# Selective scan of eight batches, seven of them with both channel halves of a state in one 1024-column scan and one 1024-column product over two PSUM banks

## The chip, the cores and the metric

One core of one Trainium2 chip. The metric is the device time of one launch in microseconds (us); the median of three runs of the kernel before is 622.71 us (619.96 to 623.46). Times inside the kernel are microseconds from the start of the profiled span.

## The reference

The input x has 8 batches of 512 tokens of 128 numbers. It is normalised (layer norm) and goes through two blocks whose results are added to x:

- a Mamba block: RMS norm, a projection to 2 x 256 channels (u and z), a causal convolution of 4 taps with SiLU, projections to the step size delta and to the 16 rows B and 16 rows C, and then, for each of 256 channels and 16 states, `h[t] = exp(delta[t] * A) * h[t-1] + delta[t] * u[t] * B[t]` over the 512 tokens with h = 0 before the first one; `y[t]` is the sum over the states of `h[t] * C[t]`, plus `u[t] * D`. Then `y * silu(z)` and a projection back to 128, plus the block's input.
- a mixture of 8 experts of width 352, of which each token takes the best 2 (SiLU gate times up, then down).

## The kernel before, in words

**Batches and states.** A batch b (0 to 7) has 16 steps k, one for each state; n = 16 b + k numbers them from 0 to 127. The 256 channels lie as two halves (hf 0 and 1) of 128 partitions with 512 columns (tokens) each. For one state and one half the work is: a decay `exp(a * delta)` of 512 columns on ACT (`decay_bank` L506, written to PSUM, or `decay` L494, written to SBUF); an input `delta * u * B`, in most steps of batches 1 to 6 a POOL product (`scaled` L911, line L921), else four scaled copies on ACT (`scaled` L518, line L531) that PE transposes into PSUM (`dbu_turn` L1376); a scan of 512 columns on DVE (`scan` L1116, line L1134), in place in the PSUM bank; and a product of 512 columns with the row C (`product` L1137, line L1151) from that bank into SBUF, which PE transposes and sums over the states (`accumulate` L1406, line L1421).

**Experts.** The 4096 tokens are sorted by expert into 72 tiles of 128 slots. Tile j is worked on around one step: POOL fetches its rows (`load` L904), PE turns them (`slots_turn` L1558), ACT copies them (`slots_out` L688, L692 and L696), PE multiplies by the gate weights (`gate` L1575) and the up weights (`up` L1583), ACT makes the tanh (`gate_out` L699, L703), DVE makes two products of 384 columns (`first_product` L1174, L1178; `second_product` L1180, L1185), PE multiplies by the down weights (`down` L1566, L1572), ACT scales the result (`out_out` L705, L710). Steps 4 to 15 of batch 1, all of batches 2 to 4 and steps 0 to 11 of batch 5 have a tile. Batches 6 and 7 have none; they sum up the experts' rows and finish the output.

**The order of the work** is written out by hand, engine by engine, in a function `step(b, k)` of each queue: SP L364, ACT L575, POOL L924, DVE L1220, PE L1627. Each engine takes its instructions in that order; semaphores couple them. In a step with a tile, before the change:

- DVE: scan of half 0, first product of the tile, product of half 0, scan of half 1, second product, product of half 1. At k = 0 the gate of the batch before (`gate` L1153, two products), at k = 9 and 14 one `unit` (L1161).
- ACT: decay of half 1 of this step, `out_out` of the tile before, preparation of later batches, decay of half 0 of the next step, `gate_out` of the next tile, `slots_out` of the tile after that, more preparation. A decay waits for the product of the step before that frees its bank (`freed` L280).
- PE: `down` of the tile before, `up` of this one, `accumulate` of the step before, `gate` of the next tile, `slots_turn` of the one after that, then convolutions, projections and so on.

**Preparation of later batches on ACT** (`early` L632, `late` L645, `z_gate` L656, `logarithm` L763), batches 1 to 5: rows at k = 1; `magnitudes` and `vanishing` at k = 2 and 3; `z_gate` and `rounded` at k = 4; `corrected` at 5; `z_gate` at 6; `half_tanh` at 8 and 14; `logarithm` at 9, which changes the activation table, so that the next exponential or tanh changes it back; `projected` at 11.

**PSUM before** (L182 to L191): eight banks of 512 columns. In batches 1 to 5 the scans of half 0 have bank 0 and those of half 1 bank 1 (`bank_of` L276); in batches 0, 6 and 7 they go round banks 0, 1 and 5. Banks 2 and 3 hold the sums over the states, 4 and 5 the work of the next batches and the tiles' transposes and down products, 6 the gate products, 7 the up products.

## Time and profile before

| | before |
|---|---|
| median of three runs | 622.71 us (619.96 to 623.46) |
| span of the profiled execution | 618.6 us |
| median less span | 4.1 us |
| DVE busy | 591.5 us, 96% of the span |
| PE busy | 541.0 us, 87% |
| POOL busy | 509.0 us, 82% |
| ACT busy | 456.0 us, 74% |
| DMA traffic | 122.99 MB, mean 199 GB/s |

The page gives the span of the profiled execution, from its first to its last instruction, and no other time of it; what lies around the span is read from the runs. A row of a timeline has start, duration, engine, line and what is written and read. On DVE and ACT an instruction may start before the record of the one ahead of it ends; so the distance from start to start, and not the duration, says what an instruction takes from a full engine, and the duration says when its result is there for one that waits for it.

### The profile page before, as it was taken

What the parts mean: (1) busy time and instruction counts of PE and PEld (TensorE: products, weight loads), DVE (VectorE), ACT (ScalarE), POOL (GpSimd) and SP (SyncE); (2) the same over time, 40 slices, a digit from 0 to 9 for tenths busy, and PEclk for the clock granted to TensorE, in tenths of its full rate; (3) what the DMA queues carried; (4) which work ended last, traced back from release to release, by engine and by line L of the source; (5) the groups of instructions that cost most, each with busy time, mean ns of one, the idle gap of its engine ahead of it and who ended that gap; (6) DMA issues with size and microseconds to landing.
All of it is one profiled execution on the core that took longest, in us unless ns stands there. A gap on an engine that the chain in (4) does not pass through costs nothing.

```text
span 618.6 us, 11479 instructions
## 1 busy us (share of the span) xinstructions
PE 541.0 (87%) x3554; PEld 421.7 (68%) x3554; DVE 591.5 (96%) x852; ACT 456.0 (74%) x916; POOL 509.0 (82%) x481
## 2 busy tenths in 40 slices
PE   5899888888988998999989899899999797778887
PEld 2367666656887777878788777887787465657564
DVE  6999959999999999999999999999999998999997
ACT  1799886139866798578886698767985679968881
POOL 5697159459999999998999989999998967885684
PEclk9899878979999999999999999999999899988999
DMA  7420209724877887878768788777984455333264
GB/s 215 143 105 1 73 1 195 291 76 175 275 242 260 265 271 258 303 240 293 263 225 299 261 270 288 243 266 264 296 271 159 153 174 224 110 97 105 64 146 91
DMA packets 60893, 122.99 MB, mean 199 GB/s; under 512 B 8218, under 2 KB 41378, under 8 KB 53794
## 3 DMA queue, kind: packets, MB, share of 16 engines
q1 hardware_dynamic: 53826, 112.42, 53.6%
q0 software_dynamic: 6288, 9.52, 7.2%
q8 instruction: 29, 0.48, 0.3%
q10 hardware_dynamic: 720, 0.33, 0.3%
q14 instruction: 30, 0.25, 0.1%
HBM read 112.77 MB, written 9.47 MB: 198 GB/s over the span
## 4 chain that ended last, share of the span: by engine, by line
PE 35%; DVE 20%; ACT 15%; issue 13%; POOL 13%; DMA 3%; DVEq 0%; ACTq 0%; POOLq 0%
DVE bank L1134 8%; POOL dbu L921 8%; PE bank L1421 6%; PE bank L1572 6%; DVE h_sb L1151 6%; PE bank L1586 4%; PE bank L1455 4%; ACT dbu L531 4%; PE bank L1580 4%; ACT da L503 3%; DMA xs<-xn_rows,src 2%; PE bank L1478 2%; POOL xs L908 2%; ACT bank L515 2%; PE bank L1384 2%
## 5 line engine op out<-in xcount | busy, mean ns | idle before, releaser
L921 POOL TENSOR_TENSOR dbu<-du,xn_all 128x512 f32<-128x512 f32 x172 | 215.4, 1275 | 21.1 <-DVE bank L1134 19.7
L1134 DVE TENSOR_TENSOR_SCAN bank<-bank,dbu 128x512 f32<-128x512 f32 x170 | 207.3, 1222 | 1.5 <-POOL dbu L921 0.5
L1151 DVE TENSOR_TENSOR h_sb<-bank,xh_all 128x512 f32<-128x512 f32 x240 | 158.8, 675 | 1.2
L515 ACT ACTIVATE bank<-delta,a_sb 128x512 f32<-128x512 f32 x170 | 116.7, 688 | 47.0 <-DVE h_sb L1151 44.0
L1421 PE MATMUL bank<-id_sb,h_sb 128*128 128x128 f32 x992 | 132.5, 277 | 12.2 <-DVE h_sb L1151 10.6
L1421 PEld LDWEIGHTS bank<-id_sb,h_sb 128*128 128x128 f32 x992 | 113.6, 143 | 23.5 <-DVE h_sb L1151 17.1
L1134 DVE TENSOR_TENSOR_SCAN bank<-da,bank 128x512 f32<-128x512 f32 x82 | 96.4, 1212 | 9.5 <-PE bank L1384 8.5
L1572 PEld LDWEIGHTS bank<-wd_sb,hid 117*128 117x128 f32 (+1 forms) x432 | 54.7, 190 | 49.7 <-DVE hid L1185 26.9
L1572 PE MATMUL bank<-wd_sb,hid 117*128 117x128 f32 (+1 forms) x432 | 64.1, 284 | 18.8 <-ACT xT L692 16.5
L908 POOL DMA_INDIRECT xs<-xn_rows,src x72 | 69.8, 970 | 12.5 <-issue 9.6
L531 ACT ACTIVATE dbu<-du_t,bc_sb 128x256 f32<-128x256 f32 x164 | 69.5, 497 | 10.8 <-PE bank L1384 7.8
L1384 PE MATMUL bank<-id_sb,dbu 128*128 128x128 f32 x328 | 53.2, 287 | 16.7 <-DVE h_sb L1151 10.5
L1384 PEld LDWEIGHTS bank<-id_sb,dbu 128*128 128x128 f32 x328 | 39.4, 148 | 36.8 <-issue 28.8
L1455 PE MATMUL bank<-xhT,wk_sb 128*128 128x512 f32 x128 | 62.6, 616 | 0.7 <-ACT xhT L474 0.7
L503 ACT ACTIVATE da<-delta,a_sb 128x512 f32<-128x512 f32 x86 | 58.4, 714 | 6.3 <-DVE bank L1134 4.5
L1580 PE MATMUL bank<-xT,wgu_sb 128*118 128x128 f32 x432 | 59.2, 273 | 0.2 <-DVE ga L1178 0.2
L1586 PE MATMUL bank<-xT,wgu_sb 128*118 128x128 f32 x432 | 59.1, 272 | 0.0
L970 POOL DMA_INDIRECT xhT<-y_slots,slot x40 | 38.6, 966 | 19.2 <-issue 6.8
L703 ACT ACTIVATE th<-bank 118x384 f32<-118x384 f32 x72 | 34.7, 482 | 25.4 <-PE bank L1580 22.2
L1586 PEld LDWEIGHTS bank<-xT,wgu_sb 128*118 128x118 f32 x432 | 52.6, 181 | 0.5 <-issue 0.5
L1580 PEld LDWEIGHTS bank<-xT,wgu_sb 128*118 128x118 f32 x432 | 52.3, 182 | 0.5 <-issue 0.4
L710 ACT ACTIVATE ys<-bank,stat 128x128 f32<-128x128 f32 x72 | 26.2, 364 | 28.6 <-PE bank L1572 27.3
(197 smaller groups left out, 894.5 us busy)
## 6 DMA issues: line engine op xcount, KB each, us to landing
xh_all<-b_rows SPq DMA_DIRECT2D x30, 1024.0 KB
xn_all<-b_rows SPq DMA_DIRECT2D x25, 1024.0 KB
wgu_sb<-in_w_gu SPq DMA_DIRECT2D x72, 352.0 KB
wd_sb<-in_w_dn SPq DMA_DIRECT2D x72, 192.0 KB
y_slots<-ys SPq DMA_DIRECT2D x72, 64.0 KB
xn_rows<-xn_all SPq DMA_DIRECT2D x2, 1040.0 KB, 11.4
out<-x_sb SPq DMA_DIRECT2D x7, 256.0 KB
x_sb<-in_x SPq DMA_DIRECT2D x2, 640.0 KB, 5.9
```

What stands on the lines that cost most here:

```text
L515: nc.scalar.activation(bank_of(b, m)[:, :], delta[b % 2][:, hf, :], ACT.Exp, scale=a_sb[:, hf, k:k + 1]).then_inc(s["da_rdy"], 1)
L531: last = nc.scalar.activation(dbuT[k % 2][:, t, :], duT[:, t, :], ACT.Copy, scale=bc_sb[q][:, t, k:k + 1])
L908: nc.gpsimd.indirect_dma_start(xs[i][:, :], None, xn_rows, bass.IndirectOffsetOnAxis(ap=src[:, j:j + 1], axis=0)).then_inc(s[f"xs_in{i}"], 16)
L921: nc.gpsimd.tensor_tensor(dbu[k % 2][:, hf, :], du[b % 2][:, hf, :], b_ring[c % 2][:, k % CH, :], ALU.mult).then_inc(s["dbu_p"], 1)
L1134: nc.vector.tensor_tensor_scan(at, da_of(n)[:, hf, :] if n in IN_SBUF else at, inp, 0.0, ALU.mult, ALU.add).then_inc(s["h_rdy"], 1)
L1151: nc.vector.tensor_tensor(h_sb[k % 2][:, hf, :], bank_of(b, 2 * k + hf)[:, :], row, ALU.mult).then_inc(s["p_rdy"], 1)
L1384: last = nc.tensor.transpose(at[:, t * P:(t + 1) * P], dbuT[k % 2][:, t, hf * P:(hf + 1) * P], id_sb[:, :])
L1421: last = MM(HT[i][:, t % 2, hf * P:(hf + 1) * P], h_sb[k % 2][:, hf, t * P:(t + 1) * P], id_sb[:, :], is_transpose=True, start=(k == 0 and ...
L1455: last = MM(at[:, :], wk_sb[:, tap, hf * P:(hf + 1) * P], xhT[:, c, tap:tap + T], start=(tap == taps[0] if c == 0 else tap == 0), stop=(ta ...
L1572: last = MM(XD[:, P:P + H], hid[j % 2][0:FN[c], c * P:(c + 1) * P], wd_sb[j % NW][0:FN[c], c, :], start=(c == 0), stop=(c == NF - 1))
L1580: last = MM(GB[0:FW, c * P:(c + 1) * P], wgu_sb[j % NW][:, c * FS:c * FS + FW], xT[j % 2][:, :], start=True, stop=True)
L1586: last = MM(UB[0:FW, c * P:(c + 1) * P], wgu_sb[j % NW][:, F + c * FS:F + c * FS + FW], xT[j % 2][:, :], start=True, stop=True)
```

## The change

- **Steps of batches 1 to 7 work on both halves at once.** Decays and inputs of the two halves lie in two neighbouring banks of one PSUM tensor (or in one SBUF tile), and one scan of 1024 columns goes over both. So that half 1 begins with h = 0, delta of the first token of half 1 is set to 1e20 by a POOL memset (`restart`), after delta * u has been made of it, so that the decay there is exp(-large) = 0; a_log's exponential is kept over 1e-15 for this by one DVE instruction that takes the place of an ACT one. One product of 1024 columns, with the row C read twice, follows. Only the last product of all stays in two halves. POOL's input product of a step is one of 1024 columns, and the gate of a batch is one product of 1024. Batch 0 keeps its halves.
- **PSUM.** Four neighbouring banks (`lane`) take the scans: in batches 1 to 5 a step with odd k has banks 0 and 1, one with even k banks 1 and 2, so bank 1 is shared by neighbouring steps; in batches 6 and 7 the steps take banks 0 and 1 and banks 2 and 3 in turn. Lane 3 is the gate products' bank, whose last 128 columns take the tiles' transposes; the up products' bank takes the down products in its last 128 columns.
- **Order.** DVE: scan, product, second product of this tile, first product of the next tile. ACT (batches 1 to 5): the next step's decay into the bank that is not shared, logarithm at k = 9, `slots_out` of the next tile, `out_out`, `gate_out`, preparation, and last the next step's decay into bank 1, which waits for this step's product. PE: `slots_turn` of the next tile, `down`, `gate` of the next tile, `up`, `accumulate`, the rest. A few PE instructions that only keep the array busy (`keep`), and the combining of experts' sums in batches 6 and 7, stand at other steps or are dropped.

The core of the diff (renamed banks, semaphore counts and the like are left out):

```diff
+            def restart(b, q):
+                pool.wait_ge(s["du_rdy"], 2 * b + 2)
+                nc.gpsimd.memset(delta[q][:, 1, 0:1], FAR).then_inc(s["reset"], 1)
...
+        def start_of(n):
+            b, k = n // S, n % S
+            return (k + 1) % 2 if b < NB - 2 else 2 * ((k + 1) % 2)
+        def window(n):
+            return lane[:, start_of(n) * T:(start_of(n) + NH) * T]
+        def freed(n, hf):
+            for m in range(n - 1, -1, -1):
+                for g in (1, 0):
+                    if bank_at(m, g) == bank_at(n, hf):
+                        return made(m, g)
+            return 0
...
 # POOL, scaled
-                pool.wait_ge(s["h_rdy"], 2 * (n - 1))
-                for hf in range(NH):
-                    nc.gpsimd.tensor_tensor(dbu[k % 2][:, hf, :], du[b % 2][:, hf, :], b_ring[c % 2][:, k % CH, :],
-                                            ALU.mult).then_inc(s["dbu_p"], 1)
+                pool.wait_ge(s["h_rdy"], past(n - 2))
+                nc.gpsimd.tensor_tensor(dbu[k % 2][:, :, :], du[b % 2][:, :, :],
+                                        b_ring[c % 2][:, k % CH, :].unsqueeze(1).to_broadcast([P, NH, T]),
+                                        ALU.mult).then_inc(s["dbu_p"], 1)
...
 # DVE
+            def scan(b, k):
+                n = b * S + k
+                at = window(n)
+                dve.wait_ge(s["da_rdy"], 2 * n + 2)
...
+                nc.vector.tensor_tensor_scan(at, decays, inp, 0.0, ALU.mult, ALU.add).then_inc(s["h_rdy"], 1)
+            def product(b, k):
...
+                dve.wait_ge(s["acc_mm"], 2 * (n - 1))
+                dve.wait_ge(s["h_rdy"], past(n))
...
+                    nc.vector.tensor_tensor(h_sb[k % 2][:, :, :], halves, row.unsqueeze(1).to_broadcast([P, NH, T]),
+                                            ALU.mult).then_inc(s["p_rdy"], 1)
...
             def step(b, k):
-                j = tile(b * S + k)
-                scan(b, k, 0)
-                if b >= 6:
-                    scan(b, k, 1)
-                if j is not None:
-                    first_product(j)
-                product(b, k, 0)
-                if b < 6:
-                    scan(b, k, 1)
-                if j is not None:
-                    second_product(j)
-                product(b, k, 1)
+                here, nxt = tile(b * S + k), tile(b * S + k + 1)
+                scan(b, k)
+                product(b, k)
+                if here is not None:
+                    second_product(here)
+                if nxt is not None:
+                    first_product(nxt)
...
 # ACT, step(b, k) of batches 1 to 5
+                if k == 0:
+                    y_evac(b - 1)
                 if b < 6:
-                    decay_bank(g, 1)
+                    decay_bank(g + 1, held(g + 1))
+                    if k == LOG_AT[b]:
+                        logarithm(b + 1)
+                    if nxt is not None:
+                        slots_out(nxt)
+                    if prev is not None:
+                        out_out(prev)
+                    if nxt is not None:
+                        gate_out(nxt)
+                    early(b, k)
+                    if k in z_step(b):
+                        z_gate(b, k)
+                    late(b, k)
+                    decay_bank(g + 1, 1 - held(g + 1))
...
 # PE, step(b, k)
-                elif g in BY_PE:
-                    dbu_turn(b, k, (1,))
+                if nxt is not None:
+                    slots_turn(nxt)
                 if prev is not None:
                     down(prev)
+                if nxt is not None:
+                    gate(nxt)
                 if here is not None:
                     up(here)
...
                 if g + 1 in BY_PE:
-                    dbu_turn(b, k + 1, (0,))
+                    dbu_turn(b, k + 1)
-                if nxt is not None:
-                    gate(nxt)
-                if nn is not None:
-                    slots_turn(nn)
...
 # PE, what the tile's products wait for
             def slots_turn(j):
+                wait(pe, "ga_rdy", j)
...
             def up(j):
-                wait(pe, "hid_rdy", j)
+                wait(pe, "ys_rdy", j)
```

## Rows read from the trace of the kernel before

**Rows 1.** The page's first line.
```profile
span 618.6 us, 11479 instructions
```

**Rows 2.** Busy time by stretch, batch 3 and batch 6: PE, PEld, DVE, ACT, POOL, clock, DMA.
```profile
272.90:345.80 72.90, 67.29 (x501) 56.78 (x502) 72.64 (x101) 57.05 (x123) 69.23 (x60) 1.00 0.80 266
...
489.40:551.80 62.40, 50.20 (x311) 36.30 (x312) 59.60 (x73) 52.63 (x100) 49.09 (x47) 0.97 0.43 151
```

**Rows 3.** Timeline of DVE, a step with a tile in batch 3: start, duration.
```profile
327.33 1.22 DVE L1134 TENSOR_TENSOR_SCAN bank<-bank,dbu 128x512 f32<-128x512 f32 x1
328.46 0.54 DVE L1178 SCALAR_TENSOR_TENSOR ga<-th,bank 118x384 f32<-118x384 f32 x1
328.92 0.68 DVE L1151 TENSOR_TENSOR h_sb<-bank,xh_all 128x512 f32<-128x512 f32 x1
329.51 1.22 DVE L1134 TENSOR_TENSOR_SCAN bank<-bank,dbu 128x512 f32<-128x512 f32 x1
330.64 0.54 DVE L1185 TENSOR_TENSOR hid<-ga,bank 118x384 f32<-118x384 f32 x1
```

**Rows 4.** Timeline of DVE, a step without a tile at the end of batch 5.
```profile
477.32 1.22 DVE L1134 TENSOR_TENSOR_SCAN bank<-bank,dbu 128x512 f32<-128x512 f32 x1
478.65 0.69 DVE L1151 TENSOR_TENSOR h_sb<-bank,xh_all 128x512 f32<-128x512 f32 x1
479.26 1.22 DVE L1134 TENSOR_TENSOR_SCAN bank<-bank,dbu 128x512 f32<-128x512 f32 x1
```

**Rows 5.** Timeline of PE and of ACT in the step of rows 3.
```profile
327.43 0.27 PE L1564 MATMUL bank<-id_sb,xs 128*128 128x128 f32 x1
328.43 0.91 PE L1572 MATMUL bank<-wd_sb,hid 117*128 117x128 f32 x6 [0.73 <-ACT xT L692]
329.18 0.82 PE L1586 MATMUL bank<-xT,wgu_sb 128*118 128x128 f32 x6
329.83 1.04 PE L1421 MATMUL bank<-id_sb,h_sb 128*128 128x128 f32 x8
...
327.63 0.49 ACT L703 ACTIVATE th<-bank 118x384 f32<-118x384 f32 x1 [0.75 <-PE bank L1580]
328.02 0.27 ACT L692 ACTIVATE xT<-bank 128x128 f32<-128x128 f32 x1
...
329.38 0.37 ACT L710 ACTIVATE ys<-bank,stat 128x128 f32<-128x128 f32 x1 [0.23 <-PE bank L1572]
```

**Rows 6.** Waits, longest in total: us, times, longest.
```profile
ACT bank L515 <- DVE h_sb L1151: 44.0, 40, 7.8
```

**Rows 7.** Timeline of ACT, step 4 of batch 3.
```profile
292.56 0.59 ACT L668 ACTIVATE du_t<-bank 128x512 f32<-128x512 f32 x1
293.04 0.60 ACT L669 ACTIVATE zs_sb<-bank 128x512 f32<-128x512 f32 x1
293.67 0.72 ACT L672 ACTIVATE zs_sb<-zs_sb,sign_sb 128x512 f32<-128x512 f32 x1
294.30 0.67 ACT L515 ACTIVATE bank<-delta,a_sb 128x512 f32<-128x512 f32 x1
...
295.72 1.14 ACT L756 ACTIVATE sp_d<-sp_y,sign_sb 128x1024 f32<-128x1024 f32 x1
```

**Rows 8.** Groups of ACT instructions by line and form: count, busy us, mean ns.
```profile
L751 ACT ACTIVATE sp_y<-sp_y 128x512 f32<-128x512 f32 x16 | 10.0, 627 | 0.1
...
L745 ACT ACTIVATE sp_m<-bank,dtb_sb 128x512 f32<-128x512 f32 x14 | 9.5, 677 | 0.5 <-PE bank L1478 0.5
```

**Rows 9.** Timeline of ACT, step 9 of batch 3, around the logarithm.
```profile
314.21 1.28 ACT L766 ACT_TABLE_LOAD   x1
315.50 1.06 ACT L766 ACTIVATE sp_d<-sp_d 128x1024 f32<-128x1024 f32 x1
316.58 1.28 ACT L515 ACT_TABLE_LOAD   x1
```

**Rows 10.** The page's groups, POOL's input product: busy, mean ns, idle before.
```profile
L921 POOL TENSOR_TENSOR dbu<-du,xn_all 128x512 f32<-128x512 f32 x172 | 215.4, 1275 | 21.1 <-DVE bank L1134 19.7
```

More of the change, by code:

```diff
@@ L601, in step @@
                         scaled(g + 1)
[L602 to L630 removed]
+                    if k in z_step(b):
+                        z_gate(b, k)
             def early(b, k):
@@ L659, in z_gate @@
                 if i == 0:
-                    wait(act, "g_rdy", 2 * b)
+                    wait(act, "g_rdy", b)
                 act.wait_ge(s["z_mm"], 2 * b + i + 1)
@@ new lines, in product0 @@
+                dve.wait_ge(s["h_rdy"], 2 * k + hf + 1)
+                nc.vector.tensor_tensor(h_sb[k % 2][:, hf, :], LANE[bank_at(k, hf)], row, ALU.mult).then_inc(s["p_rdy"], 1)
+            def scan(b, k):
+                n = b * S + k
+                at = window(n)
+                dve.wait_ge(s["da_rdy"], 2 * n + 2)
+                if n in BY_PE:
+                    dve.wait_ge(s["dbu_rdy"], 2 * turned_before(n) + 2)
+                    inp = at
+                else:
+                    dve.wait_ge(s["dbu_p"], pooled_before(n) + 1)
+                    inp = dbu[k % 2][:, :, :].rearrange("p h t -> p (h t)")
+                if n in IN_SBUF and n not in BY_PE:
+                    dve.wait_ge(s["p_rdy"], freed(n, 0))
+                decays = da_of(n)[:, :, :].rearrange("p h t -> p (h t)") if n in IN_SBUF else at
+                nc.vector.tensor_tensor_scan(at, decays, inp, 0.0, ALU.mult, ALU.add).then_inc(s["h_rdy"], 1)
@@ L1522, in part @@
                 if c == 0:
[L1523 to L1528 removed]
+                    if b == 5:
+                        pe.wait_ge(s["dut_rdy"], 3)
+                    elif b == 0:
+                        pe.wait_ge(s["o_rdy"], 6)
+                    elif b == 1:
+                        pe.wait_ge(s["dut_rdy"], 5)
+                    elif b == 2:
+                        pe.wait_ge(s["comb"], 2)
                     else:
[L1530 removed]
+                        pe.wait_ge(s["z_rdy"], 2 * NB)
                 i = SUMMED.index(b)
                 pe.wait_ge(s[f"{('first', 'both')[c]}{b}"], 16 * TT)
[L1533 removed]
+                last = MM(part_bank(b), id_sb[:, :], yg[i % 4][:, c, :], start=(c == 0), stop=(c == 1 and b < 5),
                           skip_group_check=True)
@@ L1629, in step @@
                 g = b * S + k
-                prev, here, nxt, nn = tile(g - 1), tile(g), tile(g + 1), tile(g + 2)
+                prev, here, nxt = tile(g - 1), tile(g), tile(g + 1)
                 if k == 0:
```

291 lines of the change are left out of this document (132 added, 159 removed).

## The prediction

> **What bounds the kernel now.** I read the span first [rows 1], then the busy time by stretch. In batch 3 DVE is busy 72.64 of 72.90 us, and no other engine is: POOL 69.23, PE 67.29, ACT 57.05 [rows 2]. So through the batches with expert tiles the time is the number of DVE instructions times what each takes from a full engine, and PE ran at full granted clock (1.00) all along. Batch 6 is looser: 59.60 of 62.40. The timeline says what a step costs. From start to start a scan takes 1.13 us, a 384-column product 0.46, a 512-column product 0.59 [rows 3]; two of each make 2 x (1.13 + 0.46 + 0.59) = 4.36 us a step. The durations are longer (1.22, 0.54, 0.68): about 0.09 of each record lies under the next instruction. That works because no instruction in this order needs the one just ahead of it. Where one does, at the end of batch 5, the product starts 0.11 after the scan's end instead of 0.09 before it (477.32 + 1.22 = 478.54; start 478.65 [rows 4]).
>
> **The fixed part of an instruction.** Between 384 and 512 columns a product grows by 0.13 us, 1.04 ns a column; that leaves 0.59 - 0.53 = 0.06 us fixed. The scan is shown at one size only. If its fixed part is 0.06 too, a column takes 2.09 ns and 512 more columns add 1.07 us. The bounds: at the product's 1.04 ns they would add 0.53, at no fixed part at all 1.13. I take 1.07, because the product is the nearest row of the same engine and bank; the low bound would be worth 112 x 0.54 = 60 us, and I give it little.
>
> **DVE's step after the change.** Call the scan's start T. The scan ends at 1.22 + 1.07 = 2.29. The product needs it and starts at 2.40 (the 0.11 of rows 4; the wait has the same two semaphores as there). It ends at 2.40 + 0.68 + 0.53 = 3.61 and gives way to the second tile product at 2.40 + 1.12 = 3.53; the first product of the next tile follows at 3.98, the next scan at 4.44. So joining saves 2 x 0.06 and the lost overlap takes 0.20: **a plain step goes from 4.36 to 4.44, +0.08**. Over 71 tile steps that is +5.7 us. In batches 6 and 7 two scans and two products take 2 x 1.13 + 2 x 0.59 = 3.44, after it 2.40 + 1.12 = 3.52; with rounding 32 x 0.1 = 3.2, less 0.7 for the waits that batch 6 has anyway [rows 2]: +2.5. The gates joined give 7 x 0.06 = -0.4.
>
> **A rule against a row.** Here the fixed part that joining saves is 0.06 us of engine time [rows 3]. The Trainium skill, "Perfetto Trace Analysis", section "Optimizing Scalar/DVE Operations", gives about 125 ns of data-access overhead for an instruction of this engine on PSUM and says that grouping helps when the engine is saturated; by that figure, an estimate, the 230 joined pairs would give 29 us. It also says that smaller instructions let work finish sooner where another engine waits. The rows carry less than half of the first.
>
> **The new wait: ACT's last decay.** In batches 1 to 5 bank 1 is in use by neighbouring steps, so the decay for step n+1 in it can't start before the product of step n has ended: 3.61 + 0.03 (the wait of L672 on L669 [rows 7]) + 0.69 + 0.03 = 4.37. That just fits under 4.44, if ACT is free at 3.64. Before, a half's decay had from the end of its product to its next scan, 1.13 + 0.46 + 0.59 less 0.09, some 2.1 us, and ACT waited for such products 44.0 us in all [rows 6]: it had time. Three things follow.
>
> *Steps without a tile*, k = 1 and 2 of batch 1, 12 and 13 of batch 5, took 1.94 for the half of rows 4 and 0.08 less for the other (its wait is on one semaphore): 3.80. Now they wait for the decay, 4.37: +0.57 each, 2.3. Step 3 of batch 1 gets the first tile's product, +0.6. Step 15 of batch 5 and step 0 of batch 1 have their next banks free or other work behind the product, 3.52 against 3.80, and at step 14 of batch 5 `unit` (about 0.66) lies under the wait, 4.37 against 4.46: -0.7. In all +2.2.
>
> *When ACT is free.* The first product of the step before ends at 0.08. PE turns the next tile's rows at 0.23 (0.14 for PE to start after the copy it waits for, 328.29 to 328.43 [rows 5]), 0.27 long; ACT copies at 0.54 to 0.81; PE's down has run from 0.34 to 1.17 and the gate from 1.00 (a group of six takes 0.66 from its engine) to 1.82; `out_out` 1.21 to 1.57; up 1.72 to 2.54, well before 3.53; tanh from 1.86, and ACT is free at 2.23, since 0.49 long gives way after 0.37. All lengths are those of [rows 5]. So ACT has 3.64 - 2.23 = 1.41 us for preparation, and 1.48 before DVE notices. With more, E, the next scan starts at 2.23 + E + 0.69 + 0.03 = 2.95 + E.
>
> *The steps with more.* On ACT the next one starts 0.11 before a record's end.
> - k = 2 and 3: two readings of 0.57 and an exponential of 0.52 [rows 8] are 1.66; scan at 4.61, 0.17 late each.
> - k = 4: `z_gate` takes 0.48 + 0.63 + 0.63 = 1.74 and `rounded` 1.03 [rows 7]: E = 2.77, scan at 5.72, 1.28 late. Before, these two lay around a decay, in two waits.
> - k = 6: `z_gate`, 1.74, scan at 4.69, 0.25 late.
> - k = 5, one of 1.03, and k = 8 and 14, two of at most 0.72 each: under 1.48, hidden.
> - k = 9: the logarithm stands ahead of the tile's copy. Decay to 0.52, table 1.28, logarithm 1.06 [rows 9]: the copy runs 2.78 to 3.05, the gate 3.20 to 4.02, up ends at 4.68 and the second product starts at 4.72. The tanh needs the old table back: another 1.28 [rows 9] after `out_out` at 3.60, tanh 4.89 to 5.38, first product 5.41, `unit` 0.66 behind it, scan at 6.53 against 4.44 + 0.66 = 5.10 of DVE's own: 1.43 late.
>
> Together 0.17 x 2 + 1.28 + 0.25 + 1.43 = 3.3 us a batch, **16.5 us** in batches 1 to 5. Behind the waiting decay ACT has the next step's other decay and the tile's copy; the decay starts as soon as the late one gives way, 0.11 before the scan, and ends at 0.5, when the turned rows come, so a late step doesn't make the next one late. PE waits for that copy, and catches up meanwhile.
>
> **What costs nothing, and under what.** PE has in a plain step 0.11 + 3 x 0.66 + 0.88 = 2.97 us of work against 4.44; convolutions, projection and turned sums come after it and may push the next tile by 0.9 before the up product is late. POOL's joined product is bounded by one and two of 1.28 [rows 10] and taken at two, since POOL's work grows with columns; it has from the end of scan n-2 to scan n, over 6 us, and POOL stood idle 21.1 us before it. If POOL fell behind, DVE would wait at the ends of batches. The memsets (7) stand behind the input products and hide there, as does the one small DVE instruction at the start. Fewer `keep` instructions fall in steps where PE is not waited for. Weights, rows and stores are issued by SP at the same points and at the same distance in steps.
>
> **The sum.** 5.7 + 2.5 - 0.4 + 2.2 + 16.5 = 26.5 us, against the profiled span of 618.6 [rows 1]: 645.1. The median of the runs lies 4.1 above that span, which I keep: **649 us**.
>
> **The rivals.**
> - *ACT is never late* (0.15). ACT had waits of 44.0 us to draw on, and if preparation slips into the gaps ahead of the tanh, only the first terms stand: 26.5 - 16.5 = +10, 633 us. Against it: the order is fixed, and all preparation stands behind the tanh.
> - *Faster: the fixed parts are saved and nothing is given back* (0.10). If the joined product could start right behind the joined scan as independent ones do, each of 112 steps would save 0.12 to 0.13, and if decays kept up: -14 us, 609. It decides at a gap between scan and product below 0.08 after the scan's record. The scan's low bound would stop at POOL, busy 69.23 of 72.90: 5 x 3.7 + 32 x 0.45 = 33 less, 590. Against both: [rows 4], and the product's fixed part [rows 3]. The Trainium skill's figure above would give 622.7 - 29 = 594.
> - *No change* (0.05), 620 to 626, if the joined scan doesn't lose its overlap and ACT is late by a third of the sum: -14 + 10 + 5.
> - *PE joins the chain* (0.08). Tile rows, gate, tanh, first product, then the next rows: PE's part now lies inside one step. If PE lost its full clock (1.00 in [rows 2]) down and gate would take twice as long, ACT would be free 0.9 later, and every step with E over 0.5, seven or eight a batch, would lose up to 0.9: about +5 a batch, 672 us. The row's clock speaks against it.
> - The forecast's own case has the rest, 0.62, and 638 to 661.
>
> **How the numbers follow.** Slower 0.85 is the main case, the one without late decays and PE's (0.62 + 0.15 + 0.08); faster 0.10; same 0.05. The number is the main case's. 0.5% of 622.7 us is 3 us, about what a measurement here can tell from nothing. The range reaches from 628, under the case at 633, to 668, over the main case's 661 and half of PE's: 0.10 + 0.05 + 0.04 are left out.
>
> **What would show it.** Right: scans of 2.29 us with 0.1 idle behind each; plain steps of 4.44; DVE waiting for ACT's L515 decays at k = 4, for the tanh or the up product at k = 9; steps of 4.37 at the end of batch 5. Wrong: scans under 2.2 us, products starting at the scan's end, DVE busy 99% in batches 2 to 4, or waits of DVE on POOL or on PE elsewhere.

## The result, and the profile after

The changed kernel took 668.17 us, median of four runs (666.46 to 672.61), against 621.34 for the kernel before measured beside it (619.78 to 623.46): a ratio of 1.078 (1.074 to 1.082), 46.8 us more. Run again later it took 666.56 (659.57 to 670.85, six runs), ratio 1.073 (1.068 to 1.077). Medians are of all runs of a kernel, ratios and their intervals only of those within 1.5% of its fastest. The forecast was 649, slower, with a range up to 668, so the first median lies just outside it: the sign and most of the mechanism held, the size did not. The profiled execution took 666.46 us and its span is 664.7, 46.1 over [rows 1].

The page of the changed kernel: its first line, engines, granted clock in 40 slices, and the groups that answer to [rows 8, 10] and to the scans and products of [rows 3].
```profile
span 664.7 us, 10932 instructions
...
PE 556.9 (84%) x3542; PEld 435.4 (65%) x3542; DVE 596.5 (90%) x623; ACT 464.6 (70%) x915; POOL 497.6 (75%) x402
...
PEclk9779889889999998999999999899998779899999
...
L953 POOL TENSOR_TENSOR dbu<-du,xn_all 128x1024 f32<-128x1024 f32 x86 | 203.7, 2369 | 66.9 <-DVE lane L1195 58.3
L1195 DVE TENSOR_TENSOR_SCAN lane<-lane,dbu 128x1024 f32<-128x1024 f32 x85 | 194.9, 2293 | 10.9 <-ACT lane L549 7.6
...
L549 ACT ACTIVATE lane<-delta,a_sb 128x512 f32<-128x512 f32 x170 | 110.6, 680 | 62.6 <-DVE h_sb L1210 54.9
L1210 DVE TENSOR_TENSOR h_sb<-lane,xh_all 128x1024 f32<-128x1024 f32 x111 | 136.0, 1225 | 12.4
```
A joined scan takes 2.29 us and a joined product 1.23, as worked out, and ACT waits for the joined product 54.9 us where it waited 44.0 [rows 6]. At the end of batch 5 (slices 32 and 33) the clock line falls to 7; there the line of the kernel before has nothing under 8.

Busy time by stretch in the changed kernel: batches 3 and 4, batch 6, step 9 of batch 3, step 9 of batch 4, and the end of batch 5 (columns as in [rows 2]).
```profile
291.20:370.80 79.60, 68.52 (x501) 57.06 (x500) 73.94 (x68) 59.06 (x122) 67.03 (x45) 1.00 0.77 249
370.80:451.80 81.00, 70.28 (x502) 58.73 (x500) 74.18 (x68) 59.02 (x122) 67.14 (x45) 0.98 0.73 238
...
529.80:595.80 66.00, 51.68 (x300) 38.13 (x300) 58.84 (x38) 52.36 (x99) 48.04 (x43) 0.88 0.41 142
...
335.70:342.30 6.60, 4.50 (x39) 4.34 (x40) 5.21 (x7) 6.49 (x10) 6.24 (x6) 1.00 0.58 174
415.30:423.00 7.70, 5.53 (x33) 5.37 (x34) 5.21 (x7) 6.56 (x10) 7.09 (x6) 0.78 0.60 198
...
525.00:542.10 17.10, 13.67 (x52) 10.38 (x52) 14.43 (x10) 9.42 (x17) 12.42 (x9) 0.51 0.49 176
```
Three things are to be seen. Batch 3 has DVE busy 73.94 of 79.60 us: before, it was 72.64 of 72.90, so DVE's work grew by 1.3 and its waits and gaps by 5.4. Batch 4 does the same work as batch 3 and takes 1.3 more; its clock is 0.98, and most of that sits in step 9 (7.70 for 6.60 us, clock 0.78). And for 17.1 us at the end of batch 5 the clock is 0.51, the lower of TensorE's two levels (1.2 GHz). Below, such a fall is called a dip, and a stretch in which PE waits in the chain a hole.

DVE's timeline in the changed kernel, a plain step of batch 3 (start, duration), which answers to [rows 3].
```profile
345.76 0.54 DVE L1245 TENSOR_TENSOR hid<-ga,up_bank 118x384 f32<-118x384 f32 x1
346.40 0.55 DVE L1238 SCALAR_TENSOR_TENSOR ga<-th,lane 118x384 f32<-118x384 f32 x1
346.88 2.29 DVE L1195 TENSOR_TENSOR_SCAN lane<-lane,dbu 128x1024 f32<-128x1024 f32 x1
349.27 1.23 DVE L1210 TENSOR_TENSOR h_sb<-lane,xh_all 128x1024 f32<-128x1024 f32 x1
350.41 0.55 DVE L1245 TENSOR_TENSOR hid<-ga,up_bank 118x384 f32<-118x384 f32 x1
```
Scan to product 2.39 (predicted 2.40), product to second tile product 1.14 (1.12 or 1.13), first tile product to scan 0.48 (0.46). But second tile product to first tile product is 0.64, where 0.45 was counted. The step is 4.66, not 4.44.

From scan start to scan start, worked out from such timelines (step 9 took 7.46 in batch 2, 6.82 in batch 5; step 3 of batch 1, 5.41):
```
step              before  predicted  after, batch 3   after, batch 4
plain               4.36       4.44       4.66            4.66
k = 2, 3            4.36       4.61       4.81, 4.70      4.81, 4.70
k = 4               4.36       5.72       5.74            5.73
k = 6               4.36       4.69       4.73            4.73
k = 9               5.21       6.53       6.59            7.69
no tile, batch 5    3.80       4.37       4.38 to 4.42
batches 6 and 7     3.43       3.52       3.53
```
The batches 0 to 7 grew by 2.4, 7.6, 8.2, 6.8, 7.7, 7.7, 3.6 and 2.0 us, 46.0 in all.

### The profile page after: what moved, and what is told of

The parts are those of the page before. It is cut to its first block, busy times and chain, and to the rows that moved or that the text cites. A ratio compares the mean times of both kernels' runs of the same rounds, so it can differ in the third digit from the quotient of the medians.

```text
span 664.7 us, 10932 instructions
## 1 busy us (share of the span) xinstructions
PE 556.9 (84%) x3542; PEld 435.4 (65%) x3542; DVE 596.5 (90%) x623; ACT 464.6 (70%) x915; POOL 497.6 (75%) x402
## 4 chain that ended last, share of the span: by engine, by line
DVE 42%; PE 23%; issue 16%; ACT 14%; POOL 5%; DMA 1%; DVEq 0%; ACTq 0%; POOLq 0%
DVE lane L1195 22%; DVE h_sb L1210 4%; PE front_bank L1511 4%; PE ysum L1477 4%; ACT dbu L565 4%; POOL dbu L953 4%; DVE hid L1245 4%; PE lane L1634 3%; ACT da L536 3%; PE up_bank L1641 2%; PE up_bank L1626 2%; ACT lane L549 2%; DVE h_sb L1179 2%; DVE lane L1163 2%; PE lane L1441 2%
## 5 line engine op out<-in xcount | busy, mean ns | idle before, releaser
L953 POOL TENSOR_TENSOR dbu<-du,xn_all 128x1024 f32<-128x1024 f32 x86 | 203.7, 2369 | 66.9 <-DVE lane L1195 58.3
L1195 DVE TENSOR_TENSOR_SCAN lane<-lane,dbu 128x1024 f32<-128x1024 f32 x85 | 194.9, 2293 | 10.9 <-ACT lane L549 7.6
L1477 PE MATMUL ysum<-id_sb,h_sb 128*128 128x128 f32 x992 | 139.6, 287 | 23.2 <-DVE h_sb L1210 19.2
L549 ACT ACTIVATE lane<-delta,a_sb 128x512 f32<-128x512 f32 x170 | 110.6, 680 | 62.6 <-DVE h_sb L1210 54.9
L1210 DVE TENSOR_TENSOR h_sb<-lane,xh_all 128x1024 f32<-128x1024 f32 x111 | 136.0, 1225 | 12.4
L1477 PEld LDWEIGHTS ysum<-id_sb,h_sb 128*128 128x128 f32 x992 | 119.6, 149 | 41.0 <-DVE h_sb L1210 32.3
L1634 PE MATMUL lane<-xT,wgu_sb 128*118 128x128 f32 x432 | 62.2, 281 | 16.2 <-ACT xT L721 16.2
L1641 PE MATMUL up_bank<-xT,wgu_sb 128*118 128x128 f32 x432 | 63.8, 285 | 0.5 <-ACT ys L739 0.5
L1195 DVE TENSOR_TENSOR_SCAN lane<-da,lane 128x1024 f32<-128x1024 f32 x26 | 59.5, 2287 | 2.7 <-ACT da L536 1.4
L1626 PE MATMUL up_bank<-wd_sb,hid 117*128 117x128 f32 (+1 forms) x432 | 60.1, 275 | 0.0
```

Of the source, the lines that this page charges most:

```text
L549: nc.scalar.activation(LANE[bank_at(n, hf)], delta[b % 2][:, hf, :], ACT.Exp, scale=a_sb[:, hf, k:k + 1]).then_inc(s["da_rdy"], 1)
L953: nc.gpsimd.tensor_tensor(dbu[k % 2][:, :, :], du[b % 2][:, :, :], b_ring[c % 2][:, k % CH, :].unsqueeze(1).to_broadcast([P, NH, T]), ALU. ...
L1195: nc.vector.tensor_tensor_scan(at, decays, inp, 0.0, ALU.mult, ALU.add).then_inc(s["h_rdy"], 1)
L1210: nc.vector.tensor_tensor(h_sb[k % 2][:, :, :], halves, row.unsqueeze(1).to_broadcast([P, NH, T]), ALU.mult).then_inc(s["p_rdy"], 1)
L1477: last = MM(HT[i][:, t % 2, hf * P:(hf + 1) * P], h_sb[k % 2][:, hf, t * P:(t + 1) * P], id_sb[:, :], is_transpose=True, start=(k == 0 and ...
L1626: last = MM(DOWN, hid[j % 2][0:FN[c], c * P:(c + 1) * P], wd_sb[j % NW][0:FN[c], c, :], start=(c == 0), stop=(c == NF - 1))
```

## The experiments

**E1, the first tile product doesn't wait for the second.** In the changed order `first_product` stands right behind `second_product`, which reads `ga`; it has always waited for it (`hid_rdy`), but before the change a scan lay between the two. Here it writes into the `hid` buffer of its own tile instead, and the second works in place.
```diff
-                wait(dve, "hid_rdy", j)
-                nc.vector.scalar_tensor_tensor(ga[:, :],
+                wait(dve, "dn_mm", j - 1)
+                nc.vector.scalar_tensor_tensor(hid[j % 2][:, :],
...
```


> The changed kernel, but the first tile product is written into the tile's own hid buffer and the second works in place there, so the first product of the next tile needs no longer wait for the second of this one. Theory (the prediction left out this wait between neighbours on DVE, 0.65 us from start to start in the changed kernel where 0.46 was counted): a plain tile step falls from 4.66 to 4.47 us, about 50 of them, so 8 to 11 us less than the changed kernel's 668, near 658. Rival (the wait for ACT's last decay, ending at 4.37 at the earliest, or the tile's chain through PE and ACT sets the step anyway): under 3 us less.

664.92 us (660.88 to 669.10), ratio 1.068 (1.064 to 1.072). The step came out as said, the time did not: 3 us gained of 8 to 11, and 2 against the changed kernel run again. DVE's timeline of E1, batch 3:
```profile
353.97 0.55 DVE L1243 TENSOR_TENSOR hid<-hid,up_bank 118x384 f32<-118x384 f32 x1
354.43 0.55 DVE L1237 SCALAR_TENSOR_TENSOR hid<-th,lane 118x384 f32<-118x384 f32 x1
354.89 2.29 DVE L1194 TENSOR_TENSOR_SCAN lane<-lane,dbu 128x1024 f32<-128x1024 f32 x1
```
0.46 from one tile product to the next, plain steps of 4.46. The profiled execution is the slowest of the four (669.10). In it step 9 took 7.45 to 7.78 in all five batches, step 10 up to 5.77, and the mean clock fell from 0.946 to 0.928. And one step of batch 4 (k = 13) took 7.53. PE's timeline there:
```profile
440.08 1.60 PE L1632 MATMUL lane<-xT,wgu_sb 128*118 128x128 f32 x6 [2.15 <-DMA wd_sb<-in_w_dn]
```
The gate of the next tile waits 2.15 us for the last of that tile's weights. In the changed order it stands about 2 us earlier in the step, while the transfers start where they did.

**E2, the halves back.** Scans and products of batches 1 to 7 are again two of 512 columns, next to each other, with banks and order as changed.
```diff
-                nc.vector.tensor_tensor_scan(at, decays, inp, 0.0, ...)
+                for hf in range(NH):
+                    nc.vector.tensor_tensor_scan(at[:, sl], decays[:, sl], inp[:, sl], 0.0, ...)
```


> The changed kernel with its PSUM plan, order and waits, but scan and product of batches 1 to 7 in two halves of 512 columns again (four instructions on DVE: scan, scan, product, product). Theory (joining loses more by the wait of the product on the scan right ahead of it than the fixed parts of two instructions are worth): 1.13 + 1.11 + 0.59 + 0.59 = 3.42 us instead of 3.53, so 0.11 less in each of about 90 steps that DVE or the last decay sets: 8 to 11 us less than 668, near 658. Rival (fewer, larger instructions are what a full DVE wants, about 0.06 us each): 0.12 more in each step, some 12 us more, 680.

666.47 us median of four, 656.57 to 670.24; they scatter too widely for a ratio: one run at 656.57, near the 658 expected, and three at 666 to 670. Its plain step is 4.55, steps without a tile 4.28, those of batches 6 and 7 3.42: 0.11 below the joined ones each. DVE's timeline of E2 (x2 is two in a row):
```profile
353.12 2.34 DVE L1197 TENSOR_TENSOR_SCAN lane<-lane,dbu 128x512 f32<-128x512 f32 x2
355.37 1.27 DVE L1209 TENSOR_TENSOR h_sb<-lane,xh_all 128x512 f32<-128x512 f32 x2
356.55 0.55 DVE L1243 TENSOR_TENSOR hid<-ga,up_bank 118x384 f32<-118x384 f32 x1
```
Two halves of a scan take 2.25 us to where the product starts, the joined one 2.39, and of that the joined product gives back 0.04. So joining two DVE instructions costs here, and undoing it is worth 0.11 a step. The median hardly moved: in the profiled execution, of 666.44, step 9 (7.97 at worst) and two steps of 6.98 in batch 4, the first behind late weights, took it back. The run of 656.57 was not profiled, so what this edit is worth in the total is not shown.

**E3, the rounding a step later**, so that it no longer stands with `z_gate` ahead of one decay.
```diff
-                if k == STEPS_AT[b][1] + 1:
+                if k == STEPS_AT[b][1] + (1 if b == 6 else 2):
                     rounded(b + 1)
```


> The changed kernel with ACT's rounding of the softplus (one instruction of 1024 columns) moved from step 4, where it stands behind a whole z gate, to step 5, and the one after it from 5 to 7, in batches 1 to 5. Theory (what ACT does behind the tanh delays the last decay by all that goes over 1.4 to 1.7 us): step 4 falls from 5.73 to 4.73, step 5 and 7 stay at 4.66: 5 us less than 668, near 663. Rival (step 4 waits for something else of the z gate, or PE): no change.

660.61 us median (655.31 to 668.56), ratio of the three lower runs 1.060 (1.055 to 1.065). Step 4 went from 5.73 to 4.70 in batches 2 to 5. The median lies 6 to 8 us under the two of the changed kernel, where 5 were expected; with runs 13 us apart that fits, and shows no more. The profiled run is the slowest of the four: step 9 at 7.94 in three batches, two steps of 6.88 and 6.83 in batch 4, late weights ahead of the first, and one of 6.15 in batch 5 behind late weights too. ACT's timeline of E3, steps 4 and 5 of batch 3:
```profile
309.38 0.49 ACT L732 ACTIVATE th<-lane 118x384 f32<-118x384 f32 x1 [0.29 <-PE lane L1634]
309.77 0.59 ACT L697 ACTIVATE du_t<-front_bank 128x512 f32<-128x512 f32 x1
...
311.51 1.28 ACT L549 ACTIVATE lane<-delta,a_sb 128x512 f32<-128x512 f32 x2
...
314.50 1.14 ACT L785 ACTIVATE sp_d<-sp_y,sign_sb 128x1024 f32<-128x1024 f32 x1
315.88 1.30 ACT L549 ACTIVATE lane<-delta,a_sb 128x512 f32<-128x512 f32 x2 [0.24 <-DVE h_sb L1210]
```
With one of the two ACT waits 0.24 us for DVE again: the model of ACT's time between tanh and decay holds.

**E4, no logarithm.** The preparation of batches 2 to 7 takes a copy in place of the logarithm, so that no other table is loaded; delta is then another number.
```diff
-  ACT.Ln
+  ACT.Ln if c == 1 else ACT.Identity
```


> The changed kernel with the logarithm of batches 2 to 7's softplus left out (a copy of the same size in its place), so that ACT changes no activation table there; delta is then a different number. Theory (the two table loads of 1.28 us and the logarithm ahead of the tile's copy delay gate, up and tanh at step 9): step 9 falls from 6.6 to 7.7 us to about 5.4, and the clock dip that follows the wait in three of the batches goes: 8 to 10 us less than 668, near 659. Rival (step 9 is long for its unit on DVE and PE's turn of the states' sums): under 3 us.

654.60 us, median of three (653.92 to 660.54; a fourth execution took 1827.25 us, which nothing in these profiles explains and which is left out; with it the median is 657.57), ratio 1.058 (1.051 to 1.064). Step 9 fell to 5.32 in batches 2 to 5, and batches 3 and 4 are alike, by stretch:
```profile
286.20:364.60 78.40, 68.60 (x501) 57.05 (x500) 73.93 (x69) 56.63 (x120) 67.19 (x45) 1.00 0.75 249
364.60:443.00 78.40, 68.69 (x501) 57.07 (x500) 73.92 (x68) 56.63 (x120) 67.20 (x45) 1.00 0.74 247
```
1.3 us of step 9 are the delay by ACT's two table loads (1.43 predicted); the 1.3 on top in batches 2 and 4 was the clock, and it stayed full there. But step 9 of batch 1 took 6.53, without a table load too. PE's timeline there:
```profile
174.39 1.61 PE L1634 MATMUL lane<-xT,wgu_sb 128*118 128x128 f32 x6 [0.55 <-ACT xT L721]
175.79 1.49 PE L1641 MATMUL up_bank<-xT,wgu_sb 128*118 128x128 f32 x6
```
PE waited 0.55 us for the tile's copy, and its groups are as slow as behind the long hole; the granted clock from 174.4 to 177.8 is 0.51, a dip without that hole. So the table load is not the only thing that can bring one.

**G1, PE kept fed.** At step 9 the turned sum and the skip product are issued ahead of the gate that waits for ACT; at the end of batch 5 PE gets work without use (`keep`).
```diff
+                full = 0 < b < 6 and k == 9
+                if full:
+                    accumulate(g - 1)
+                    skip(b)
                 if nxt is not None:
                     gate(nxt)
...
+                if b == 5 and 12 <= k < 15:
+                    pe.wait_ge(s["ga_rdy"], NJ)
+                    keep(GB)
```


> The changed kernel with PE's work put into two holes: at step 9 of batches 1 to 5 the sum of the step before and the skip product (16 transposes and products) stand between down and gate, where PE waits for the tile's copy behind the logarithm, and in steps 12 to 14 of batch 5 one product of 512 columns that only keeps the array busy is put back. Theory (PE idle in the chain lets its granted clock fall to half for 3.4 us and more, and the slow tile chain that follows costs DVE another 1 to 2 us): no dip at step 9 and none of 17 us around the end of batch 5; step 9 at 6.6 in all five batches instead of up to 7.9, step 10 at 4.66, batch 6 under 65: 4 to 8 us less than 668. Rival (the dips are not what makes steps 9 and 10 uneven): the same step times, under 2 us.

662.62 us (661.71 to 663.32), ratio 1.068 (1.064 to 1.072). No dip fell on step 9 in any batch, and the scatter of the four runs is 1.6 us where it was 6 to 11. PE's timeline in step 9 of batch 4, in the changed kernel:
```profile
415.67 0.83 PE L1626 MATMUL up_bank<-wd_sb,hid 117*128 117x128 f32 x6
418.44 1.39 PE L1634 MATMUL lane<-xT,wgu_sb 128*118 128x128 f32 x6 [1.94 <-ACT xT L721]
419.62 1.49 PE L1641 MATMUL up_bank<-xT,wgu_sb 128*118 128x128 f32 x6
```
and in G1:
```profile
413.86 0.83 PE L1627 MATMUL up_bank<-wd_sb,hid 117*128 117x128 f32 x6
414.53 1.04 PE L1478 MATMUL ysum<-id_sb,h_sb 128*128 128x128 f32 x8
415.40 1.95 PE L1490 MATMUL ysum<-dd_sb,u_sb 128*128 128x128 f32 x16
417.19 0.82 PE L1635 MATMUL lane<-xT,wgu_sb 128*118 128x128 f32 x6
417.84 0.82 PE L1642 MATMUL up_bank<-xT,wgu_sb 128*118 128x128 f32 x6
```
In the changed kernel PE idles 1.94 us for the tile's copy; after that its groups of six take 1.39 and 1.49 instead of 0.82, and DVE waits 2.28 for the up product. In G1 the hole is filled and the clock stays, but the fill itself delays the gate, so step 9 takes 7.06 everywhere: a dip of 1.1 in three batches is exchanged for 0.5 in five. The `keep`s at the end of batch 5 did not help (13.7 us at the lower level there, after 17.1).

That end has a change of its own. The kernel before issues `keep`s in steps 12 to 15 of batch 5 and in step 0 of batch 6; the changed one issues none there, and G1 has those of steps 12 to 14 back. PE's longest idle time there is in step 14, in the kernel before and in the changed one:
```profile
485.05 1.09 PE L1421 MATMUL bank<-id_sb,h_sb 128*128 128x128 f32 x8 [1.75 <-DVE h_sb L1151]
...
525.57 1.97 PE L1477 MATMUL ysum<-id_sb,h_sb 128*128 128x128 f32 x8 [3.29 <-DVE h_sb L1210]
```
In G1 it is 2.44.

**G2, F1 and F2, all decays in SBUF two steps ahead.** PSUM has no bank left for a joined scan's decays one step further ahead, so I tried SBUF. G2 is the changed kernel with them; F1 is the order of before with joined scans and products in batches 1 to 5, and POOL's product joined; F2 is its control, the kernel before with halves and only the decays moved. The core of the edit, as it stands in G2 (F1 and F2 place the two halves of a decay apart):
```diff
-        IN_SBUF = [0] + BY_PE[:-(S - 2)] + ...
+        IN_SBUF = list(range(6 * S)) + [n for n in BY_PE[:-(S - 2)] if n >= S] + ...
-                    decay_bank(...)
+                    if g + 2 < 6 * S:
+                        decay(g + 2)
```


> The changed kernel with the decays of batches 1 to 5 written to the three SBUF tiles that the other batches use, two steps ahead at the head of ACT's step, so that none waits for a product. Theory (the last decay behind ACT's preparation costs 1.07 us at step 4 and 0.05 to 0.15 at 2, 3 and 6, and 0.6 in each step without a tile): steps 2, 3, 4 and 6 at 4.66, steps without a tile at 3.7 instead of 4.38: about 10 us less than 668, near 658. Rival (ACT's preparation then delays the tile's copy and tanh of the next step by as much): step 5 grows by what step 4 loses, under 3 us.

> The kernel before, its order and PSUM plan kept, but in batches 1 to 5 one scan of 1024 columns over banks 0 and 1 and one product of 1024, with the tile's products between them as before (scan, first tile product, product, second tile product), decays two steps ahead in SBUF, POOL's input product joined; batches 0, 6 and 7 in halves as before. Theory (joining itself saves 2 x 0.06 us where no instruction needs its neighbour; the loss came from the new order): a tile step of 2.20 + 0.46 + 1.13 + 0.46 = 4.25 instead of 4.36, about 10 us less than the kernel before's 621.3, near 612. Rival (POOL, busy 69 of 73 us a batch, or a tile chain through PE sets the step): 621 within 3; second rival (joined instructions lose in any order): slower than 625.

> The kernel before with halves and order kept, and only the decays of batches 1 to 5 moved to SBUF two steps ahead: the control for the run with joined scans in the old order. Theory (DVE alone sets the step of 4.36 us, and ACT's place of the decays is worth nothing): 621 within 2. Rival (decays ahead free something by themselves): under 618, and then only the rest of the other run's gain is the joining's.

757.09 us (ratio 1.219, 1.214 to 1.224), 750.80 (1.210, 1.206 to 1.214) and 760.37 (1.227, 1.222 to 1.232). None came near what was expected, and the control, in which nothing is joined, shows why. The scan, POOL's input product and POOL's gather of rows in F2, by form:
```profile
L1137 DVE TENSOR_TENSOR_SCAN bank<-da,dbu 128x512 f32<-128x512 f32 x164 | 338.5, 2065 | 1.0 <-POOL dbu L922 0.8
...
L922 POOL TENSOR_TENSOR dbu<-du,xn_all 128x512 f32<-128x512 f32 x172 | 252.2, 1489 | 65.2 <-DVE bank L1137 64.9
L909 POOL DMA_INDIRECT xs<-xn_rows,src x72 | 123.5, 1716 | 12.2 <-issue 7.7 <-DVE src L1105 1.2
```
and the joined scan and the gather in F1:
```profile
L1138 DVE TENSOR_TENSOR_SCAN twin<-da,dbu 128x1024 f32<-128x1024 f32 x80 | 286.4, 3579 | 34.2 <-POOL dbu L932 30.1 <-ACT da L510 1.9 <-issue 1.8
...
L920 POOL DMA_INDIRECT xs<-xn_rows,src x72 | 188.9, 2623 | 13.3 <-issue 10.4 <-DVE src L1119 1.9 <-ACT stat L704 0.2
```
A scan with decays and inputs both in SBUF takes 2.07 us beside POOL where one with its decays in PSUM takes 1.22 [rows 3]; joined it takes 3.58 in F1 instead of 2.29, and POOL's work stretches too (the product from 1275 to 1489 ns in F2, the gather from 970 to 1716 in F2 and 2623 in F1). So these three tell nothing of the joining in the old order; that stays untried, since its decays would need a ninth bank.

**H1, every wait named so far taken out at once** (E1, E2, E3, the turned sum ahead of the gate at step 9, `keep`s at the end of batch 5), and **H2**, the same without the logarithm as in E4.

> The changed kernel with four edits at once: tile products in place (no wait between them), scans and products of batches 1 to 7 in halves again, the rounding moved from step 4 to 5, and at step 9 the sum of the step before ahead of the tile's gate on PE, with kept products at the end of batch 5. Theory (the order's waits, one by one, make up the loss): plain tile steps of 1.13 + 1.11 + 0.59 + 0.59 + 0.46 + 0.46 = 4.34 us, as before the change, step 4 near 4.6, batches 6 and 7 at 3.42 a step; what stays is step 9 (6.6), steps 2, 3 and 6 (4.7 to 4.8) and the clock: 636 to 646. Rival (each wait taken out only uncovers the next, through PE or the ring of the shared bank): over 655.

> The same four edits, and the logarithm of batches 2 to 7 left out as in the earlier run without it (a copy in its place, so delta is a different number). Theory: step 9 falls from 6.6 to 5.0, 1.6 x 5 = 8 us less than the run with the four edits, and with it the clock dips there: 628 to 638. Rival (the logarithm is hidden once the rest is gone): no difference over 2 us.

642.61 us (639.86 to 643.74), ratio 1.035 (1.032 to 1.039), and 634.44 (631.24 to 639.24), ratio 1.024 (1.019 to 1.029): both inside what was expected. H1 by stretch (batches 3 and 6), then its waits in the whole span:
```profile
281.00:357.20 76.20, 68.86 (x502) 57.09 (x501) 73.00 (x101) 58.68 (x122) 67.00 (x45) 1.00 0.77 257
...
507.50:572.60 65.10, 50.95 (x300) 38.12 (x300) 58.83 (x71) 52.36 (x99) 47.98 (x44) 0.89 0.41 144
```
```profile
DVE lane L1197 <- ACT lane L549: 14.7, 30, 1.8
...
DVE hid L1242 <- PE up_bank L1638: 6.6, 5, 1.3
```
Plain steps are back at 4.36. What is left over the kernel before in batch 3 is 3.35 us (k = 2, 3, 4, 6, 8 and 9), and DVE's waits there are 1.7 us for ACT's decays, in five places, and 1.3 for the up product at step 9: the late-decay term nearly by itself. But it is not the size that the model gives. Of the predicted 3.3 us the rounding at step 4 was 1.0, and H1 has moved it; the model's figure for H1 is 2.3. ACT is later than modelled at k = 2 (4.95) and k = 8 (4.96), which was counted as hidden.

**F3, only POOL's product joined**, in the kernel before: its two halves, one instruction of 1024 columns.
```diff
-                for hf in range(NH):
-                    nc.gpsimd.tensor_tensor(dbu[k % 2][:, hf, :], ...)
+                nc.gpsimd.tensor_tensor(dbu[k % 2][:, :, :], ...)
```


> The kernel before with nothing changed but POOL's input product of a step joined to one of 1024 columns (2.37 us instead of 2.50). Theory (POOL has waits to spare except at the ends of batches, where DVE waited 0.12 to 0.27 us for it): 0.5 to 1 us less than the kernel before, hardly to be told from nothing. Rival (the scan of half 0 now waits for the whole product): 1 to 5 us more.

618.21 us (616.60 to 622.72, 12 runs) against 620.41 (17 runs), ratio 0.9972 (0.9951 to 0.9993). Its group:
```profile
L920 POOL TENSOR_TENSOR dbu<-du,xn_all 128x1024 f32<-128x1024 f32 x86 | 203.7, 2369 | 30.9 <-DVE bank L1134 30.3
```
POOL saves 2 x 1275 - 2369 = 181 ns a pair, 11.7 us of its time. Its wait for DVE grows by 10.6 us (19.7 before), and 2 us reach the end, where 0.5 to 1 was expected. This part of the change costs nothing.

**A0, the changed kernel again**, beside H1 to F3.

> The changed kernel as it is, on the same chip as the three others, for a base: 664 to 673 us, with plain tile steps of 4.66 and with clock dips whose number and places differ from run to run.

666.56 us (659.57 to 670.85); the profiled one, at the lower edge, has span 658.0 and clock 0.961, against 664.7 and 0.946. Unchanged batch 0 took 92.16 us in it and 95.08 in the first profile (92.65 before); step 9 again spread, 6.59, 7.11, 6.59, 7.32, 6.59; plain steps were 4.66 in both. The two spans differ by 6.6 us: 2.9 in batch 0, 1.1 in batch 5 and 2.7 in batch 6, where the granted clock differs; batches 1 to 4 are alike within 0.1, with a dip at step 9 of batches 2 and 4 in both.

## Why the prediction was right in kind and short in size

**What held.** The scan's 2.29, the gap behind it, steps without a tile (4.37 predicted, 4.38), batches 6 and 7 (3.52, 3.53), and the late decays: 5.72 for k = 4 (5.73), 4.69 for k = 6 (4.73), 6.53 for k = 9 (6.59 where the clock was full). For k = 2 and 3 the model's 4.61 was short (4.81 and 4.70), and not by the tile products' wait: step 2 takes 4.81 in E1 too. E3 and E4 each took one of these delays out and the step fell as the model has it. That H1 leaves 3.35 us in batch 3, near the 3.3 predicted for all late decays, is luck, as said at H1. POOL and the fixed 0.06 us were taken rightly. The 4.1 us kept above the span came out at 3.5.

**The step that failed** is in "DVE's step after the change": the second tile product at 3.53, "the first product of the next tile follows at 3.98". 0.45 is the distance between two instructions that need nothing of each other. But `first_product` waits on `hid_rdy`, since `ga` is one buffer. I had applied that very rule to scan and product, from [rows 4], and not to the pair that the new order brings together, because the wait is in no line of the diff. It costs 0.64 - 0.45 = 0.19 a step, wherever ACT isn't later still; step 14 shows it too (5.32 = 4.66 + 0.66 for `unit`). E1 is the proof: without that wait the step is 4.46. A plain step had 4.44 predicted; the other 0.02 or 0.03 are in the distances around it.

**The second miss was a price left as a rival.** "PE joins the chain", the case in which PE loses its full clock, stood at 0.08 as something that holds all along or not at all; "The row's clock speaks against it". That row is of the old order and says nothing of the holes that the new one makes. In the steps with a tile PE now idles for up to 1.94 us at a time (1.34 before), and the clock fell to its lower level for 3.4 us at step 9 of batches 2, 4 and 5. G1 fills that hole, and no dip falls there. The Trainium skill, "TensorE: Matmul & The Clock Gate", section "HAM oscillation — how this bites in real kernels", describes such a fall where TensorE waits between stretches of work, there 3 to 5 us for DMA. The trace agrees in kind (groups of six in 1.39 us after the hole, 0.82 without it), with ACT as the cause and with a shorter wait, 1.94 us.

But the hole alone does not decide. Batches 3 and 4 have the same one, and only batch 4 dips. E1, with holes of 2.26 to 2.33 us at step 9, has a dip there in all five batches; H1, with 1.69, has none; and E4 has none in batches 2 to 5 but one in batch 1, behind 0.55 us. Longer holes went with more dips; what makes a given one is not shown. Nor is the scatter of 10 us: it lies elsewhere in the two profiled executions of the changed kernel, and the runs of E4 still spread by 6.6.

**A third part was put at nothing.** "Fewer `keep` instructions fall in steps where PE is not waited for" was wrong about the place: at the end of batch 5, where they went, PE's clock was low for 17.1 us in the profiled execution, and the first steps of batch 6 grew. That the missing `keep`s are the reason is not shown, since G1 puts three of the five steps' back and the clock falls all the same.

The sum, on the profiled spans:
```
predicted                                                       26.5
batch 3 grew 6.8, not 4.6 (mostly hid_rdy): 2.2 x 71 / 16        9.8
clock, batches 2 and 4 against 3: 1.33 each; 5: 1.2; 1: 0.8      4.7
clock, batch 6: 5.99 and 4.96 for 4.69 and 3.54                  2.7
batch 0, whose work is unchanged                                 2.4
rest                                                             0.0
measured, 664.7 - 618.6                                         46.1
```
Of the 2.2 us in batch 3 the wait on `hid_rdy` is some 1.9: E1 took 0.19 out of each step that neither ACT nor PE held up, about ten a batch. The 0.8 of batch 1 is its step 3, 5.41 with a dip on it and 4.70 in E2, where none fell there. The terms of batches 5 and 6 are read against A0. The batch 0 term is scatter: in A0 it is -0.5.

**Why taking out single parts gained little.** E1 and E2 shortened each plain step by 0.20 and 0.11 as they should, and the medians moved by 3 and 2 us. In the executions profiled, none of them the fastest of its kernel, a faster DVE meets the same fixed hole at step 9 with less of PE's work left around it (7.78 for 6.59 to 7.69) and reaches the gate before its weights; whether the fastest ones escape this wasn't profiled. I wrote that weights, rows and stores are issued "at the same distance in steps": true in steps, and not in microseconds within the step, since the gate moved ahead of the turned sums. Together (H1) the parts gave 26 us, 668 to 643, where the medians of E1, E2, E3 and G1, one by one, lie 3, 2, 8 and 6 lower, 18 in all.

**The rivals.** "Faster, fixed parts saved" is out: the product starts 0.10 after the scan, and E2 shows each joining of scan and product as a loss of 0.11, not a gain. The estimate of 29 us gained by grouping, from the Trainium skill ("Perfetto Trace Analysis", "Optimizing Scalar/DVE Operations"), finds no support in any run. Its other sentence, that smaller instructions let work finish sooner, is of an engine that isn't full and keeps others waiting; E2's 0.11 comes on the full engine itself, whose product waits for its own scan. "ACT is never late" is out by step 4 (5.73, and 4.70 in E3) and by the waits that H1 has left, 14.7 us in all. "PE joins the chain" was partly true, and with the overlooked wait and batch 0's scatter it makes the difference between 649 and 668.

**What stays open.** H1 still lies 22 us over the kernel before: some 19 in batches 1 to 5 (3.35 in batch 3; 5.2 in batch 1, of which 1.6 are its step 3, 6.31 with a dip on it and 4.69 in H2 without) and 4 in batches 6 and 7. At the end of batch 5 the clock falls in every version of the new order, for 3.4 us in A0 and for 10 to 17 in the others; why, and why G1's `keep`s don't hold it, was not found. Nor was it looked into why the long waits for weights of E1, E2 and E3 fall mostly into batch 4. And G1, E4 and H1 change the hole and the work around it together, so none of them isolates what makes a dip. Of the versions tried, only F3 beats the kernel before, by 0.3%.

## What to carry to other kernels

When an order is changed, list for each pair that becomes adjacent on an engine what the second needs of the first, also by waits that the diff leaves alone: here an independent neighbour starts 0.09 us before the record ahead ends, a dependent one 0.10 after, and over a step that made 0.30 us of 4.36 here, two such pairs. Joining instructions pays on the engine with slack (POOL: 181 ns a pair) and costs on the bound one if it takes away the independent work between producer and consumer. And an engine that comes into the chain gets holes: ask what fixed block (here a table load on ACT) will make the longest, and what work is ready to be put into it.

## What the runs showed of the hardware

- A DVE scan with one operand in PSUM took 1.22 us for 512 columns and 2.29 for 1024, with POOL busy 82% and 75% of the span, and none over 1.23 and 2.30. With both operands in SBUF beside POOL it took 2.07 and 3.58 on average, at most 4.66 (F2) and 5.81 (F1), and POOL's gather went from 0.97 to 1.72 and 2.62 us. F2's timelines of DVE and of POOL show it scan by scan:
```profile
383.67 1.22 DVE L1137 TENSOR_TENSOR_SCAN bank<-da,dbu 128x512 f32<-128x512 f32 x1
...
385.85 4.66 DVE L1137 TENSOR_TENSOR_SCAN bank<-da,dbu 128x512 f32<-128x512 f32 x1
...
383.92 1.74 POOL L909 DMA_INDIRECT xs<-xn_rows,src  x1
385.67 1.29 POOL L434 TENSOR_TENSOR sp_m<-sp_m,sp_e 128x512 f32<-128x512 f32 x1
386.91 2.50 POOL L922 TENSOR_TENSOR dbu<-du,xn_all 128x512 f32<-128x512 f32 x2
```
The first scan meets a gather and takes 1.22, and the gather 1.74; the second meets three products of POOL in a row, which end at 389.41, and takes 4.66: 1.10 after their end. The Trainium skill, "SBUF — State Buffer", section "Who interferes with whom", says that a DVE instruction with two SBUF inputs contends with a GpSimd instruction that reads SBUF, that one with at most one does not, and that issue order decides who blocks. The runs agree: the scan that starts ahead of the gather takes its usual 1.22, and the one that starts behind a product of POOL waits out that one and the two after it. In F2 it cost 140 us over 620.
- Two halves in a row take less than one joined instruction where something waits for the result: 2.25 us to the start of the product against 2.39.
- With the clock at its lower level for 3.4 us at step 9, batches 2 and 4 of the changed kernel took 1.33 us longer than batch 3, which had no dip; a group of six matmuls took 1.39 us instead of 0.82.
